# A post-norm attention and feed-forward layer on eight cores: the first v weights in two column halves, other orders at the start and end of attention, the last y half in two quarters

## The chip, the cores and the metric

The kernel runs on the 8 cores of one Trainium2 chip, one batch element of 2048 tokens per core, with no exchange between cores. The metric is the device time of the slowest core in microseconds, as a median over runs.

## The reference

What one core computes for its `x` [2048, 1024], cut to what matters (16 heads of 64, 8 chunks of 256 tokens; attention stays within a chunk; one expert, the last of 8, is computed for all tokens and scaled by its router probability):

```python
q, k, v = split(x @ Wqkv.T)                     # heads of 64
lam = sigmoid(relu(log(pos + 1) @ Wl1.T + bl1) @ Wl2.T + bl2)   # per head and token
scores = einsum('bhnqd,bhnkd->bhnqk', qc, kc) * scale * lam     # lam over k
out = einsum('bhnqk,bhnkd->bhnqd', softmax(scores), vc) @ Wout.T + bout
x = layernorm(x + out)
h = gelu(x @ W1[7] + b1[7])
y = (h @ W2[7] + b2[7]) * softmax(x @ Wr.T)[:, 7:8]
return layernorm(x + y)
```

## The kernel before

Each engine has a program of its own, written out by hand in the order in which it issues; the engines meet only through counting semaphores (`wait_ge`, `then_inc`). There is no scheduler: an instruction that waits holds up everything behind it on its engine.

**Start.** `first_qk` on TensorE multiplies zeros (`zeros(n)`, 128x512 products of a cleared piece of `pex` into a bank that is not used yet) while the first weights travel, mixes in `lam_unit(0..3)` (small fp32 products for lam), and computes q and k of the first head pair as their weights and x chunks land. The DMAs that convert float32 to bf16 all go through one queue, GpSimd's, in the order of `gpsimd_program`: wq0, x chunk 2, wk0, x chunk 3, the first v weights (`wv_load(0)`: 2048 columns, twice the bytes of a q or k load), wq1, wk1, the second v weights, and so on. SyncE issues the small loads (`lc`, `sel`, the identity, `cst`). ScalarE computes the table of h1 for lam (Ln, then Relu, which needs `lc`), then four sigmoids; VectorE splits lam into three bf16 parts (`lam_split(s)`, five instructions for each of four stretches s of 512 tokens).

**Attention.** 68 half steps, numbered i. With g = i // 2 and u = i - 2, an even half step does `score_pair(u // 2)` (two units of scores, one head pair and one chunk each), lam rows, q of pair g, a transpose of probabilities (`p_transpose`), k of pair g; an odd one a transpose, a v unit (`v_unit(g + 1)`), and the product with v (`av_pair`), where some carry a unit of the output projection (`wo_unit`). VectorE takes the row maxima of both score units (`row_max`), copies the transposed probabilities out (`pt_out`), copies k out times lam, and takes reciprocals; ScalarE does the exponentials and copies q, v and the av product out; GpSimd scales the probabilities and adds `bout` to x (`add_bout`). `lam_split(1..3)` stand in half steps 1, 3 and 5 of VectorE; the first use of split 1 is in half step 16. PSUM is full: bank `b6_ps` takes q and v units in turn, `tr_ps` the transposes, so each unit waits until the one before has been copied out.

**Feed-forward.** `h_unit(gi, f)` multiplies 512 tokens with 128 columns of W1 (8 products of 512 columns, `n = 32 gi + f`, one of four score banks each, so `h_unit` n waits for gelu n - 4); `y_unit` multiplies 128 tokens with half the columns of W2 (32 products). The first four h units stand among the last half steps. VectorE adds y to x, takes the statistics and normalises (`ln2_tile`); SyncE stores each half of a tile.

## Time and profile before

| | |
|---|---|
| median of 3 runs | 778.22 us (777.69 to 779.69) |
| the profiled execution's own time | 776.68 us |
| its span on the slowest core (core 2) | 775.2 us |
| spans of the 8 cores | 772.4 to 775.2 us |
| TensorE busy | 752.1 us (97%) |
| VectorE, ScalarE, GpSimd busy | 42%, 43%, 28% |

The time counts the slowest core from launch to end; the span runs from a core's first to its last instruction. A busy TensorE is one on which a product is in flight, whatever it computes: the zeros of the start count too.

### The profile page before, as it was taken

How to read it: one execution, taken by the hardware profiler on the slowest of the kernel's cores; microseconds unless marked ns; L12 is line 12 of the kernel's file. 1: busy time of each engine (PE TensorE's matmuls, PEld its weight loads, DVE VectorE, ACT ScalarE, POOL GpSimd, SP SyncE). 2: the span in 40 equal slices, each digit the busy share in tenths (PEclk: the TensorE clock that was granted, in tenths of full speed). 3: DMA queues.
4: the chain of work that ended last, by engine and by line, in shares of the span. 5: the costliest groups of instructions: out<-in, count | busy, mean ns of one | idle time of the engine just before them, and what ended most of it. 6: DMA issues, size and time to landing. Idle time of an engine off the chain costs nothing.

```text
span 775.2 us, 13128 instructions; the slowest of 8 cores (772.4 to 775.2 us)
## 1 busy us (share of the span) xinstructions
PE 752.1 (97%) x4207; PEld 361.7 (47%) x4284; DVE 325.4 (42%) x624; ACT 335.6 (43%) x850; POOL 216.0 (28%) x395
## 2 busy tenths in 40 slices
PE   7999999999999999999999999999999999999996
PEld 2555555545554554444444444444444444444442
DVE  3675666666666667354054400145200253100333
ACT  5677767777777676423311244200233100334010
POOL 8254876666666667330000000000000000000000
PEclk9999999999999999999999999999999999999999
DMA  8999797779766679899811200012200022100021
GB/s 156 171 162 174 139 170 125 128 138 152 146 125 132 104 151 257 255 154 292 261 55 55 81 28 0 2 55 82 81 1 1 1 84 80 55 1 1 29 81 55
DMA packets 38226, 81.76 MB, mean 105 GB/s; under 512 B 12944, under 2 KB 13072, under 8 KB 37008
## 3 DMA queue, kind: packets, MB, share of 16 engines
q0 software_dynamic: 14688, 28.84, 25.8%
q1 hardware_dynamic: 23328, 51.55, 21.6%
q10 hardware_dynamic: 144, 0.52, 0.4%
q8 instruction: 37, 0.61, 0.3%
q14 instruction: 29, 0.24, 0.1%
HBM read 90.60 MB, written 30.41 MB: 156 GB/s over the span
## 4 chain that ended last, share of the span: by engine, by line
PE 92%; issue 2%; DVE 2%; ACT 1%; DMA 1%; POOL 0%; DVEq 0%; ACTq 0%; POOLq 0%
PE b_ps L424 40%; PE sc_ps L424 31%; PE av_ps L424 10%; PE tr_ps L424 7%; PE tr_ps L591 3%; DMA lc_sb<-lc 1%; ACT pex L855 1%; DVE nm L968 1%; POOL pex L377 0%; PE tr_ps L441 0%; DVE pts L964 0%; DVE lamrow L983 0%; DVE lamq L988 0%; DVE lamq L986 0%; ACT x1bf L830 0%
## 5 line engine op out<-in xcount | busy, mean ns | idle before, releaser
L424 PE MATMUL sc_ps<-x1T,w1r 128*128 128x512 bf16 x750 | 167.8, 379 | 2.3 <-ACT hT L850 1.3
L850 ACT ACTIVATE hT<-sc_ps,cst_sb 128x512 bf16<-128x512 f32 x128 | 87.5, 687 | 173.2 <-PE sc_ps L424 173.1
L377 POOL TENSOR_SCALAR pex<-pex,rr 128x256 bf16<-128x256 bf16 x256 | 119.2, 481 | 105.9 <-DVE rr L939 105.7
L855 ACT ACTIVATE pex<-sc_ps,nm 128x256 bf16<-128x256 f32 x256 | 118.4, 489 | 18.1 <-DVE nm L968 16.6
L424 PE MATMUL b_ps<-xT,wqkvT 128*128 128x512 bf16 x510 | 120.7, 379 | 4.8 <-issue 4.5
L424 PEld LDWEIGHTS sc_ps<-x1T,w1r 128*128 128x128 bf16 x768 | 74.7, 98 | 90.2 <-issue 1.7
L424 PE MATMUL b_ps<-w2sb,hT 128*128 128x512 bf16 x502 | 111.3, 379 | 0.5
L1077 DVE SCALAR_TENSOR_TENSOR xres<-bbc,p,xres 128x1024 f32<-128x1024 f32 x16 | 20.5, 1280 | 155.1 <-ACT xres L899 155.1
L968 DVE TENSOR_REDUCE nm<-sc_ps 128x4 f32<-128x1024 f32 x64 | 74.9, 1211 | 11.3 <-PE sc_ps L424 10.9
L424 PEld LDWEIGHTS b_ps<-w2sb,hT 128*128 128x128 bf16 x512 | 50.0, 98 | 60.5
L424 PEld LDWEIGHTS b_ps<-xT,wqkvT 128*128 128x128 bf16 x512 | 48.4, 98 | 50.9 <-issue 1.9
L899 ACT ACTIVATE xres<-xres,nmr,rstd 128x1024 f32<-128x1024 f32 x16 | 19.4, 1234 | 116.3 <-DMA xres<-z1d 116.3
L424 PE MATMUL b_ps<-woT,aoT 128*128 128x512 bf16 x254 | 60.2, 379 | 0.2 <-issue 0.2
L424 PE MATMUL b_ps<-wqkvT,xT 128*128 128x512 bf16 (+1 forms) x272 | 58.6, 360 | 0.3 <-ACT qT L869 0.3
L424 PE MATMUL tr_ps<-w2sb,hT 128*128 128x512 bf16 x250 | 56.4, 379 | 0.3
L855 ACT ACTIVATION_READ_ACCUMULATOR pex<-sc_ps,nm 128x1 f32 x256 | 56.6, 221 | 0.0
L424 PE MATMUL av_ps<-w2sb,hT 128*128 128x512 bf16 x252 | 56.3, 379 | 0.2
L964 DVE COPY pts<-tr_ps 128x1024 bf16<-128x1024 bf16 x64 | 43.8, 685 | 29.9 <-PE tr_ps L591 29.9
L424 PE MATMUL sc_ps<-x1T,w1f 128*128 128x512 bf16 x250 | 55.6, 379 | 0.4 <-issue 0.2
L591 PEld LDWEIGHTS tr_ps<-identbf,pex 128*128 128x128 bf16 x512 | 33.6, 98 | 18.0 <-issue 4.3
L591 PE MATMUL tr_ps<-identbf,pex 128*128 128x128 bf16 x512 | 39.0, 219 | 2.1 <-DVE pts L964 1.2
L424 PEld LDWEIGHTS av_ps<-w2sb,hT 128*128 128x128 bf16 x256 | 25.1, 98 | 30.2
(111 smaller groups left out, 619.0 us busy)
## 6 DMA issues: line engine op xcount, KB each, us to landing
w1img<-w POOLq DMA_DIRECT2D x32, 256.0 KB, 5.5
xres<-z1d SPq DMA_DIRECT2D x16, 512.0 KB, 3.3
out<-xres SPq DMA_DIRECT2D x32, 256.0 KB, 2.4
w1r<-w1img SPq DMA_DIRECT2D x3, 2048.0 KB, 18.7
xring<-x SPq DMA_DIRECT2D x10, 512.0 KB, 5.9
z1d<-xring SPq DMA_DIRECT2D x10, 512.0 KB, 5.5
w2img<-w POOLq DMA_DIRECT2D x20, 256.0 KB, 4.7
w2sb<-w2img SPq DMA_DIRECT2D x5, 1024.0 KB, 15.9
```

The costliest lines, as they stand in the source:

```text
L377: k = e.tensor_scalar(q, q, rr[:, (u % 2) * 4 + j:(u % 2) * 4 + j + 1], 1.0, ALU.mult, ALU.mult)
L424: return e.matmul(out, lhsT, rhs, start=start, stop=stop, skip_group_check=True)
L591: i = e.transpose(tr_ps[:, d:d + 128], pex[:, o:o + 128], identbf[:, :])
L850: e.activation(hT[:, f * 512:f * 512 + 512], sc_ps[:, (n % 4) * 512:(n % 4) * 512 + 512], AF.Gelu, bias=cst[:, f:f + 1], scale=1.0).then_i ...
L855: return e.activation(pex[:, (u % 4) * 1024 + j * 256:(u % 4) * 1024 + j * 256 + 256], sc_ps[:, (u % 2) * 1024 + j * 256:(u % 2) * 1024 + ...
L899: e.activation(xf(t), xf(t), AF.Identity, bias=nmr[:, t:t + 1], scale=rstd[:, t:t + 1]).then_inc(sem["x1id"], 1)
L964: e.tensor_copy(pts[:, (v % 2) * 1024:(v % 2) * 1024 + 1024], tr_ps[:, :]).then_inc(sem["tr_out"], 1)
L968: e.tensor_reduce(nm[:, (u % 2) * 4:(u % 2) * 4 + 4], ap(sc_ps, 2048, 128, 0, (u % 2) * 1024, (256, 4), (1, 256)), AX.X, ALU.max, negate=T ...
L1077: e.scalar_tensor_tensor(xf(t), bbc[:, :], p, xf(t), ALU.mult, ALU.add).then_inc(sem["xb2"], 1)
```

## The change

- **v weights.** The first v load becomes two of half the columns each (`wv0_load(0)`, `(1)`), with semaphores `wv0` and `wv0b`; the weights lie in another order in memory, so that a half holds 128 columns for each of 8 slices of the contraction. `first_v(0)` and `first_v(1)` replace v units 0 and 1: each computes 128 columns for all four token blocks, 32 products of 128 columns, where before two units made 16 products of 256 columns each. `score_pair(0)` stands between the two. The v units 2 and 3 and those of later stretches read the weights through a strided view.
- **Start.** 26 zeros before `lam_unit(0)` and 5 behind it (before: 10 and 14); `lam_unit(2)` behind q(2, 3). ScalarE does all four Ln before it waits for `lc`. SyncE waits for `wv0b` before it issues `cst`.
- **lam.** `lam_split(1..3)` in half steps 7, 9 and 11 instead of 1, 3 and 5.
- **av.** `av_pair(4)` and its copy `av_out(4)` go from half step 13 to 14, behind the scores (on ScalarE behind the first two exponentials).
- **bout.** `add_bout(11)` in half step 59 instead of 61.
- **Last half steps.** `h_unit(0, 0)` ahead of `p_transpose(62)`, `h_unit(0, 1)` ahead of `p_transpose(63)`, `h_unit(0, 2)` ahead of `av_pair(31)`; on ScalarE gelu 0 to 2 ahead of `av_out(31)`, gelu 3 ahead of the last `ln1_act`.
- **End.** The last y half becomes two quarters of 256 columns (64 products of 256 columns instead of 32 of 512), each added and taken into the statistics by itself; the second half of the last tile is normalised and stored by ScalarE.

TensorE from the first zeros to q of the second pair (sc_ps<-h_57 is `lam_unit`, b_ps<-xT,wqkvT q and k, the rows with wqkvT,xT v). Before:

```order
L424 MATMUL av_ps<-pex 128x512 x10
L424 MATMUL sc_ps<-h_57,lc_sb 16x512
L424 MATMUL av_ps<-pex 128x512 x14
L424 MATMUL b_ps<-xT,wqkvT 128x512 x2
...
L424 MATMUL b_ps<-xT,wqkvT 128x512 x10
L424 MATMUL av_ps<-lamq,sel 128x512
L424 MATMUL b_ps<-wqkvT,xT 128x256 x16
L424 MATMUL tr_ps<-wqkvT,xT 128x256 x16
L424 MATMUL sc_ps<-kT,qT 128x256 x8
L424 MATMUL b_ps<-lamq,sel 128x512
L424 MATMUL b_ps<-xT,wqkvT 128x512 x16
```

And in the changed kernel, on the same engine and from the same place:

```order
L435 MATMUL av_ps<-pex 128x512 x26
L435 MATMUL sc_ps<-h_57,lc_sb 16x512
L435 MATMUL av_ps<-pex 128x512 x5
...
L435 MATMUL b_ps<-xT,wqkvT 128x512 x10
L435 MATMUL av_ps<-lamq,sel 128x512
L435 MATMUL b_ps<-wqkvT,xT 128x128 x16
L435 MATMUL tr_ps<-wqkvT,xT 128x128 x16
L435 MATMUL sc_ps<-kT,qT 128x256 x8
L435 MATMUL b_ps<-wqkvT,xT 128x128 x16
L435 MATMUL tr_ps<-wqkvT,xT 128x128 x16
L435 MATMUL b_ps<-lamq,sel 128x512
```

The first scores (sc_ps<-kT,qT) now stand behind half of the first v products instead of behind all of them, and 26 of the zeros ahead of the first `lam_unit`.

VectorE around half steps 7 to 9 of the changed kernel; in the kernel before, these five rows of `lam_split` (L1031 to L1038) stood in half steps 1, 3 and 5, and here a reciprocal followed the copy of `pts` at once:

```order
L1014 COPY pts<-tr_ps 128x1024
L1031 CAST lamq<-lamrow 16x512
L1033 TENSOR_TENSOR lamrow<-lamrow,lamq 16x512
L1035 CAST lmid<-lamrow 16x512
L1036 CAST lamq<-lamrow 16x512
L1038 TENSOR_TENSOR lamq<-lamrow,lmid 16x512
L989 RECIPROCAL rr<-sm 128x4
L1018 TENSOR_REDUCE nm<-sc_ps 128x4 x2
```

The row maxima (L1018) of the next half step stand right behind the five rows that came.

ScalarE in the last half step (lnt and rstd are the first layer norm's root, L895 `av_out`, L830 `ln1_act`, L850 gelu). Before:

```order
L820 ACTIVATE lnt<-mv,posb 128x1
L822 ACTIVATE rstd<-lnt 128x1
L895 CAST aoT<-av_ps 128x512
L830 ACTIVATE x1bf<-xring,nmr,rstd 128x1024
L850 ACTIVATE hT<-sc_ps,cst_sb 128x512 x32
```

And in the changed kernel:

```order
L864 ACTIVATE lnt<-mv,posb 128x1
L866 ACTIVATE rstd<-lnt 128x1
L900 ACTIVATE hT<-sc_ps,cst_sb 128x512 x3
L945 CAST aoT<-av_ps 128x512
L900 ACTIVATE hT<-sc_ps,cst_sb 128x512
L874 ACTIVATE x1bf<-xring,nmr,rstd 128x1024
L900 ACTIVATE hT<-sc_ps,cst_sb 128x512 x28
```

Three gelus moved ahead of the last copy of the av product, a fourth ahead of the last `ln1_act`.

The diff, cut to its core:

```diff
@@ sync_program
+        e.wait_ge(sem["wv0b"], 16)
         e.dma_start(cst[:, :], cst_d.ap()).then_inc(sem["cst"], 16)
@@ gpsimd_program
+    def wv0_load(e, wh):
+        e.dma_start(wqkvT[:, 16384 + wh * 1024:16384 + wh * 1024 + 1024],
+                    bass.AP(wv_d, wh * 1024, [[2048, 128], [1, 1024]])).then_inc(sem["wv0b" if wh else "wv0"], 16)
-        wv_load(e, 0)
+        wv0_load(e, 0)
+        wv0_load(e, 1)
-            if i >= 17 and i % 4 == 1:
+            if i >= 17 and i % 4 == 1 and i < 61:
                 add_bout(e, (i - 17) // 4)
+            if i == 59:
+                add_bout(e, 11)
+            if i == 65:
+                add_bout(e, 12)
@@ first_qk
-            zeros(10)
+            zeros(26)
             e.wait_ge(sem["lc"], 16)
             lam_unit(0)
-            zeros(14)
+            zeros(5)
             ...
             lam_unit(1)
-            lam_unit(2)
             e.wait_ge(sem["x0c"], 2)
             q(2, 3)
+            lam_unit(2)
@@ tensor_program
+        def first_v(wh):
+            e.wait_ge(sem["wv0b" if wh else "wv0"], 16)
+            if wh == 0:
+                b6_bank(("v", 0))
+            for half in range(2):
+                bank = y_ps[0] if half else b6_ps
+                for t2 in range(2):
+                    for cc in range(8):
+                        o = 16384 + wh * 1024 + cc * 128
+                        i = mm(bank[:, t2 * 256 + wh * 128:t2 * 256 + wh * 128 + 128], xT_at(0, cc, (2 * half + t2) * 128, 128),
+                               wqkvT[:, o:o + 128], cc == 0, cc == 7)
+                if wh:
+                    i.then_inc(sem["v1_mm" if half else "b6_mm"], 1)
+        def y_last():
+            for qt in range(2):
+                if qt:
+                    e.wait_ge(sem["z2"], 29)
+                bank = y_ps[0] if qt else y_ps[3]
+                for f in range(32):
+                    o = W2_PLACE[f // 4] * 4096 + (f % 4) * 1024 + 512 + qt * 256
+                    i = mm(bank[:, 0:256], hT[:, f * 512 + 384:f * 512 + 512], w2sb[:, o:o + 256], f == 0, f == 31)
+                i.then_inc(sem["y_mm"], 1)
@@ half steps of TensorE
-            if 0 <= u < NU and not odd:
+            if 2 <= u < NU and not odd:
                 score_pair(u // 2)
+            if i == 14:
+                av_pair(4)
                 if g == 0:
-                    v_unit(0)
-                if g + 1 < NP:
+                    first_v(0)
+                    score_pair(0)
+                    first_v(1)
+                elif g + 1 < NP:
                     v_unit(g + 1)
             if i == 66:
                 wo_unit(23)
+                h_unit(0, 0)
                 p_transpose(62)
-                h_unit(0, 0)
             if i == 67:
+                h_unit(0, 1)
                 p_transpose(63)
-                h_unit(0, 1)
+                h_unit(0, 2)
                 av_pair(31)
-                h_unit(0, 2)
@@ vector_program
-            elif g < 3:
-                lam_split(e, g + 1)
+            elif 3 <= g < 6:
+                lam_split(e, g - 2)
@@ ln2_last (the last tile of ln2_tile)
+        for n in range(3):
+            w = 512 if n == 0 else 256
+            ...
+            e.scalar_tensor_tensor(x, (y_ps[2], y_ps[3], y_ps[0])[n][:, 0:w], p, x, ALU.mult, ALU.add).then_inc(sem["z2"], 1)
+            ...
+        e.bn_aggr(m, bns[:, 0:24]).then_inc(sem["mv2"], 1)
+        e.wait_ge(sem["rs2"], 4)
+        e.tensor_scalar(nr, m[:, 0:1], r, -1.0, ALU.mult, ALU.mult).then_inc(sem["nmr_l"], 1)
+        e.tensor_scalar(xf(15, 0), xf(15, 0), m[:, 0:1], r, ALU.subtract, ALU.mult).then_inc(sem["nrm2"], 1)
@@ scalar_program
+    def out_last(e):
+        e.wait_ge(sem["nmr_l"], 1)
+        e.activation(xf(15, 1), xf(15, 1), AF.Identity, bias=nmr[:, 0:1], scale=rs2[:, 1:2]).then_inc(sem["nrm_l"], 1)
+        e.wait_ge(sem["nrm_l"], 1)
+        e.dma_start(bass.AP(out_d, 15 * 128 * 1024 + 512, [[1024, 128], [1, 512]]), xf(15, 1)).then_inc(sem["out_l"], 16)
```

## Rows read from the trace of the kernel before

**Rows 1.** The first line of the profile's page

```profile
span 775.2 us, 13128 instructions; the slowest of 8 cores (772.4 to 775.2 us)
```

**Rows 2.** TensorE timeline, core 2, start: start us, us, instruction, [idle before]

```profile
8.31 1.86 PE L424 MATMUL sc_ps<-h,lc_sb 64*16 64x512 f32 x2 [1.89 <-ACT h L749]
...
10.11 5.49 PE L424 MATMUL av_ps<-pex 128*128 128x512 bf16 x14
...
15.43 0.59 PE L424 MATMUL b_ps<-xT,wqkvT 128*128 128x512 bf16 x2
...
19.70 2.33 PE L424 MATMUL b_ps<-xT,wqkvT 128*128 128x512 bf16 x10
...
22.55 1.91 PE L424 MATMUL b_ps<-wqkvT,xT 128*128 128x256 bf16 x16 [0.30 <-ACT qT L869]
...
26.90 3.62 PE L424 MATMUL b_ps<-xT,wqkvT 128*128 128x512 bf16 x16 [0.16 <-issue]
```

**Rows 3.** TensorE timeline, core 1, its first v unit

```profile
20.05 1.91 PE L424 MATMUL b_ps<-wqkvT,xT 128*128 128x256 bf16 x16 [1.18 <-DMA wqkvT<-wv]
```

**Rows 4.** DMA issues of x chunk 3, then the first v weights, by line: issue start, time to landing

```profile
L317 POOL DMA_DIRECT2D xT<-xt x1: 547/547/547, 3.9 to 3.9; - x1
...
DMA to landing us min/median/max: 14.5/14.5/14.5
...
L329 POOL DMA_DIRECT2D wqkvT<-wv x1: 557/557/557, 4.4 to 4.4; - x1
...
DMA to landing us min/median/max: 17.1/17.1/17.1
```

**Rows 5.** Groups by form, core 2: the transposes of 128 columns

```profile
L591 PE MATMUL tr_ps<-identbf,pex 128*128 128x128 bf16 x512 | 39.0, 219 | 2.1 <-DVE pts L964 1.2 <-POOL pex L377 0.9
```

**Rows 6.** VectorE timeline, core 2, half steps 3 to 12

```profile
31.39 0.38 DVE L981 CAST lamq<-lamrow 16x512 bf16<-16x512 f32 x1
...
34.92 2.32 DVE L968 TENSOR_REDUCE nm<-sc_ps 128x4 f32<-128x1024 f32 x2
...
42.94 2.33 DVE L968 TENSOR_REDUCE nm<-sc_ps 128x4 f32<-128x1024 f32 x2
...
55.29 0.18 DVE L939 RECIPROCAL rr<-sm 128x4 f32<-128x4 f32 x1
...
56.94 2.36 DVE L968 TENSOR_REDUCE nm<-sc_ps 128x4 f32<-128x1024 f32 x2 [1.48 <-PE sc_ps L424]
...
64.44 2.36 DVE L968 TENSOR_REDUCE nm<-sc_ps 128x4 f32<-128x1024 f32 x2 [1.47 <-PE sc_ps L424]
```

**Rows 7.** TensorE timeline, core 2, the same stretch

```profile
38.10 0.61 PE L591 MATMUL tr_ps<-identbf,pex 128*128 128x128 bf16 x8 [0.84 <-DVE pts L964]
...
46.12 0.61 PE L591 MATMUL tr_ps<-identbf,pex 128*128 128x128 bf16 x8 [0.34 <-DVE pts L964]
...
61.11 0.61 PE L591 MATMUL tr_ps<-identbf,pex 128*128 128x128 bf16 x8
...
71.76 0.63 PE L424 MATMUL av_ps<-pts,vtok 128*64 128x256 bf16 x8 [0.82 <-ACT vtok L887]
```

**Rows 8.** TensorE, then ScalarE timeline, core 2, last half steps

```profile
303.93 0.61 PE L591 MATMUL tr_ps<-identbf,pex 128*128 128x128 bf16 x8 [0.45 <-POOL pex L377]
...
314.75 3.61 PE L424 MATMUL sc_ps<-x1T,w1r 128*128 128x512 bf16 x16 [1.31 <-ACT hT L850]
...
311.37 1.24 ACT L830 ACTIVATE x1bf<-xring,nmr,rstd 128x1024 bf16<-128x1024 f32 x1 [1.70 <-PE tr_ps L441]
...
312.63 1.28 ACT L850 ACT_TABLE_LOAD   x1
```

**Rows 9.** VectorE timeline, core 2, the end

```profile
768.56 0.75 DVE L1081 SCALAR_TENSOR_TENSOR xres<-b_ps,p,xres 128x512 f32<-128x512 f32 x1 [5.29 <-PE b_ps L424]
...
769.48 0.69 DVE L1085 BATCH_NORM_STATS2 bns<-xres 128x6 f32<-128x512 f32 x1 [0.17 <-DVE xres L1081]
...
771.28 1.00 DVE L1097 TENSOR_SCALAR xres<-xres,mv,rs 128x512 f32<-128x512 f32 x2 [0.79 <-ACT rs L837]
```

More of the change, by code:

```diff
@@ L29 @@
 SEM_NAMES = (
-    "cst", "lc", "c_id", "bout_in", "b2_in", "pos", "iota", "logpos", "h1", "small",
+    "cst", "lc", "c_id", "bout_in", "b2_in", "pos", "iota", "logpos", "h1", "small", "nmr_l", "nrm_l", "out_l",
     "lam_mm", "lam", "lam0", "lsplit", "c_sel", "warm", "x0c", "l0_mm", "l0_out", "v1_mm", "v1_out", "ln_set",
@@ L36 @@
 ) + tuple(f"wq{j}" for j in range(8)) + tuple(f"wk{j}" for j in range(8)) \
-  + tuple(f"wv{n}" for n in range(4)) + tuple(f"wo{n}" for n in range(4)) \
+  + ("wv0b",) + tuple(f"wv{n}" for n in range(4)) + tuple(f"wo{n}" for n in range(4)) \
   + tuple(f"xt{b}{n}" for b in range(2) for n in range(4)) \
@@ L267, in sync_program @@
         for t in range(NT):
-            for jh in range(2):
+            for jh in range(2 if t < NT - 1 else 1):
                 e.wait_ge(sem["nrm2"], 2 * t + jh + 1)
@@ L703, in tensor_program @@
                 wo_unit(WO_BY_HS[i])
-            if 0 <= u - 2 < NU and (u - 2) % 2 and i < 65:
+            if 0 <= u - 2 < NU and (u - 2) % 2 and i < 65 and i != 13:
                 av_pair((u - 2) // 2)
@@ L746, in scalar_program @@
         e.activation(h1[:, 0:512], iota[:, :], AF.Ln, bias=posb[0:64, 0:1], scale=1.0).then_inc(sem["logpos"], 1)
-        e.wait_ge(sem["lc"], 16)
-        e.wait_ge(sem["logpos"], 1)
-        e.activation(h1[:, 0:512], h1[:, 0:512], AF.Relu, bias=bl1col, scale=wl1col).then_inc(sem["h1"], 1)
         for s in range(1, 4):
             e.activation(h1[:, s * 512:s * 512 + 512], iota[:, :], AF.Ln, bias=posb[0:64, s:s + 1], scale=1.0).then_inc(sem["logpos"], 1)
+        e.wait_ge(sem["lc"], 16)
         e.wait_ge(sem["logpos"], 4)
-        for s in range(1, 4):
+        for s in range(4):
             e.activation(h1[:, s * 512:s * 512 + 512], h1[:, s * 512:s * 512 + 512], AF.Relu,
@@ L769, in scalar_program @@
                 rstd_rows(e, LN1_BY_HS[i])
+            if i == 67:
+                for n in range(3):
+                    gelu(e, n)
             if not odd and 0 < g < NP:
@@ L792, in scalar_program @@
                 exp_part(e, u, 3).then_inc(sem["ex"], 1)
-            if 0 <= u - 2 < NU and (u - 2) % 2:
+            if 0 <= u - 2 < NU and (u - 2) % 2 and i != 13:
                 av_out(e, (u - 2) // 2)
@@ L796, in scalar_program @@
                 rstd_rows(e, LN1_BY_HS[i])
+            if i == 67:
+                gelu(e, 3)
             if i in LN1_BY_HS:
                 ln1_act(e, LN1_BY_HS[i])
-            if i == 67:
-                for n in range(4):
-                    gelu(e, n)
         for gi in range(4):
@@ L813, in scalar_program @@
                     rstd_out(e, 12 + tt)
+                if gi == 3 and tt == 3:
+                    out_last(e)
                 if tt < 2:
@@ L1078, in ln2_tile @@
         e.wait_ge(sem["xb2"], t + 1)
+        if t == NT - 1:
+            return ln2_last(e, p)
         for jh in range(2):
@@ L1097, in ln2_tile, with ln2_last @@
             e.tensor_scalar(xf(t, jh), xf(t, jh), m[:, 0:1], r, ALU.subtract, ALU.mult).then_inc(sem["nrm2"], 1)
+    def ln2_last(e, p):
+        m, r, nr = mv2[:, 2:4], rs2[:, 1:2], nmr[:, 0:1]
+        e.wait_ge(sem["mv2"], 15)
+        for n in range(3):
+            w = 512 if n == 0 else 256
+            c0 = 1024 + (0, 512, 768)[n]
+            e.wait_ge(sem["y_mm"], 31 + n)
+            x = xres[:, c0:c0 + w]
+            e.scalar_tensor_tensor(x, (y_ps[2], y_ps[3], y_ps[0])[n][:, 0:w], p, x, ALU.mult, ALU.add).then_inc(sem["z2"], 1)
+            e.wait_ge(sem["z2"], 31 + n)
+            for c in range(w // 256):
+                k = n + 1 if n else c
+                k = e.bn_stats(bns[:, k * 6:k * 6 + 6], xres[:, c0 + c * 256:c0 + c * 256 + 256])
+            k.then_inc(sem["bn2"], 1)
+        e.wait_ge(sem["bn2"], 33)
+        e.bn_aggr(m, bns[:, 0:24]).then_inc(sem["mv2"], 1)
+        e.wait_ge(sem["rs2"], 4)
+        e.tensor_scalar(nr, m[:, 0:1], r, -1.0, ALU.mult, ALU.mult).then_inc(sem["nmr_l"], 1)
+        e.tensor_scalar(xf(15, 0), xf(15, 0), m[:, 0:1], r, ALU.subtract, ALU.mult).then_inc(sem["nrm2"], 1)
     with nc.Block() as block, nc.allow_low_precision(
@@ L1147 @@
         "wv": np.ascontiguousarray(np.concatenate([
-            wqkv[2 * C:2 * C + 512].reshape(2, 256, 8, 128).transpose(0, 3, 2, 1).reshape(2, 128, 2048),
+            wqkv[2 * C:2 * C + 512].reshape(2, 2, 128, 8, 128).transpose(0, 4, 1, 3, 2).reshape(2, 128, 2048),
             wqkv[2 * C + 512:].reshape(512, 2, 4, 128).transpose(1, 3, 2, 0).reshape(2, 128, 2048)], axis=0)),
```

24 lines of the change are left out of this document (13 added, 11 removed).

## Prediction

> **What bounds the kernel now.** I read the page first: TensorE is busy for 97% of the span, so what a change can win is TensorE's idle time, time in which it multiplies zeros, and what lies behind its last product. The spans of the cores go from 772.4 to 775.2 us [rows 1], with the same program; the time is that of the slowest, core 2, so the change is costed there. The timeline of TensorE shows where the cores differ. On core 2 it multiplies zeros until 15.6, starts q at 15.43, the last ten products of q and k at 19.70, v at 22.55 and q of the second pair at 26.90 [rows 2]. On core 1 v starts at 20.05, after 1.18 us of waiting for its weights [rows 3]: 2.5 us earlier, and its span is the 772.4. So what a core loses ahead of its first v unit it keeps to the end. Behind that point I looked on TensorE's timeline for idle time, and there is little: 0.84 and 0.34 us for `pts`, 0.82 for v's copy [rows 7], 0.45 for GpSimd and 1.31 for a gelu in the last half steps [rows 8]. Behind the last product stands a chain of VectorE and ScalarE, from 768.56 to about 772.3 [rows 9], and a store.
>
> **The start.** On core 2 x chunk 3 landed at 3.9 + 14.5 = 18.4 and the first v weights at 4.4 + 17.1 = 21.5 [rows 4]. They are neighbours in one queue, so the v load took 3.1 us of it, and its first half should land at 18.4 + 1.55 = 19.95, the second still at 21.5. TensorE can only use that if it is ahead. Before, the 14 zeros took 0.39 us each and the two products behind them 0.59 together, against 3.62 for 16 of the same size later (0.226) [rows 2]: most of the zeros ran at the lower of the clock's two levels (512 columns at 1.2 GHz are 0.427 us), the products behind them at 2.4 GHz. Products without a pause had begun at 8.31 with `lam_unit(0)` [rows 2], so the level had risen at 15.6 at the latest, 7.3 us on. The 26 zeros begin where the first ten do now, at about 2.0; if the rise takes as long again, 17 of them run at 0.427 until 9.3 and nine at 0.22, until about 11.3; `lam_unit(0)` takes about 0.95 at the upper level, five zeros 1.1: q starts at about 13.3. From there to the last ten products was 4.27 us (15.43 to 19.70), the same units: 17.6. From there to v was 2.85 us, ScalarE's copy of q included: v starts at 20.45, half a microsecond after its weights. The first scores then come 1.8 us into v instead of behind it, and ScalarE, VectorE and the exponentials start earlier by more than TensorE does. From v to q of the second pair was 4.35 us and contains the same arithmetic: 24.8 instead of 26.90. **Gain 2.1.**
>
> Bounds. If the half lands no earlier than the whole (21.5), v gains 1.05 only. The 64 products of 128 columns replace 32 of 256 (16 in 1.91 us, 0.119 each [rows 2]). The nearest row for 128 columns, with one weight load each, is a transpose: 0.219 for one [rows 5] and 0.61 for eight [rows 7], so (0.61 - 0.22) / 7 = 0.056 each and 64 x 0.056 = 3.6 against 3.8. At worst a narrow product takes as long as a wide one and 3.8 us are added. I take 0.056, since shape and weight load are the same. A rule speaks against it: the Trainium skill (TensorE: Matmul & The Clock Gate, Back-to-back issue gap) gives about 81 ns per product for sustained pairs of weight load and product at 128 columns; by it the 64 would take 5.2 us, an estimate, and the gain of the start would be 0.5. The transposes of this trace, pairs too, go at 56.
>
> Costed at nothing here: the extra DMA issue delays GpSimd's later loads by 0.56 us [rows 4], but these land 17 us and more after their issue and are held by the queue, not by it (without that cover 0.56). `cst` now waits on SyncE for 21.5 us; it is first needed by a gelu, whose table is loaded at 312.63 [rows 8], and behind it on SyncE stand only loads of half step 10 and later. The four Ln run while ScalarE would wait for `lc`; the zeros cover the later first Relu.
>
> **The middle.** `lam_split` with the reciprocal behind it takes 34.92 - 31.39 = 3.5 us of VectorE [rows 6]. In half steps 3 and 5 it made the row maxima late, and TensorE's transpose came 3.18 us behind them (34.92 to 38.10, 42.94 to 46.12), waiting 0.84 and 0.34 [rows 6, 7]. In half steps 7, 9 and 11 VectorE has only 1.48 us of idle time ahead of the row maxima [rows 6]: the maxima come 3.5 - 1.5 = 2.0 late, or 1.8 when the reciprocal is counted once. A transpose normally stands 4.17 behind them (56.94 to 61.11), so there is 1.0 of margin: the first split stalls TensorE by about 0.8. While the splits follow each other, VectorE's loop sets the period: 8.0 us from one pair of maxima to the next (34.92 to 42.94) against 7.5 (56.94 to 64.44), so 0.5 to 0.6 for each of the other two. Together 0.8 + 0.6 + 0.6 = 2.0. The split of half step 1, which cost nothing before, would now stand in front of the earlier first maxima; it goes there too. What goes away is 0.84 + 0.34, and the 0.82 of `av_pair(4)`: behind the scores, v's copy has half a microsecond more. But ScalarE is late there too, by the same VectorE loop, so I leave 0.2 of that wait. Sum: 2.0 lost and 1.8 won, **loss 0.2.** Bounds: a win of 2.0 if the splits fit, a loss of 3 x 2.0 - 1.8 = 4.2 if each shows its whole lateness. I take the row that shows splits one after another.
>
> **The last half steps.** The transpose that waited 0.45 for GpSimd now has an h unit of 1.7 us ahead of it; that product needs only exponentials which were done before. The 1.31: `h_unit` 4 waits for gelu 0, which stood behind `ln1_act`, itself held 1.70 us by a transpose, and behind a table load of 1.28 [rows 8]. Now the table load needs only the first h unit, done some 8 us before `h_unit` 4. **Gain 1.8.** Late next is the copy of the last av product, behind three gelus; `wo_unit(24)` waits for it, but two h units (3.5 us) stand ahead of that. Bounds 0 and 2.1 (the drains of two transposes besides). `add_bout(11)`: GpSimd is not the bound; 0, at most 0.45, a wait of the size seen.
>
> **The end.** 64 products of 256 columns for 32 of 512: 64 x 0.119 = 7.6 at most against 32 x 0.226 = 7.2; with overlap about 0.1 is lost. Behind the last product, 0.75 (add) and 0.69 (statistics) for 512 columns [rows 9] become those for 256. If half of each were saved it would be 0.72, with a fixed part for each instruction about 0.5. The two normalisations took 1.00 in a row; now one goes to ScalarE, where 1024 columns take 1.24 [rows 8], so half of it some 0.65, behind a small extra VectorE instruction (about 0.15) and a semaphore: no gain. **Gain 0.4.**
>
> **Sum.** 2.1 - 0.2 + 1.8 + 0.4 = 4.1: span 775.2 to 771.1, the profiled execution's 776.68 to 772.6. The median of the runs shown, 778.22, lies 1.54 above that execution, so I forecast 778.22 - 4.1 = 774.1. No change to be told apart here is 0.3%, 2.3 us: 775.9 to 780.6.
>
> **Rivals.**
> - *The start stays with the DMAs.* The half lands as late as the whole. For it: core 1 waits for v weights already. Against: the landings follow each other at even distance. Gain of the start about 1: 778.2 - 3.0 = 775.2. Chance 0.12.
> - *The narrow products are slow,* 0.08 each, between the transposes and the wide ones, because every one needs a weight load: 64 x 0.08 = 5.1, 1.5 more than counted, 778.2 - 2.6 = 775.6. For it: no row shows a stream of such products, only eight at a time. Chance 0.05. The Trainium skill's rule named above is of this size.
> - *The splits turn into the new wait.* Each shows its whole 2.0 us; for it speaks that three stand in successive steps where VectorE idles only 1.48. Middle -4.2: 778.2 - 0.1 = 778.1, no change. Half of that still leaves 776.1. Chance 0.12.
> - *The end of attention gives nothing,* because ScalarE's or VectorE's new order holds the next h unit: 778.2 - 2.3 = 775.9. Chance 0.06.
> - *The clock falls in the start* (the other side). TensorE, now ahead of its data, waits for wk0, chunk 3 and the v half, and runs from q to the second pair at the lower level. Its work there is about 10.5 us at the upper level, so 10.5 more, some 1 of it inside waits: start -7.4, total +5.4, 783.6. From 8 of these 10.5 us on, the kernel is slower by 0.3%. Against: on core 1 the v products right behind a wait of 1.18 ran 16 in 1.91, the upper level [rows 3], and the waits that I find are shorter. Chance 0.04.
>
> **How the numbers follow.** The forecast has 0.61; its own range is 772.5 to 775.5, by 0.5 for each of start and end and 0.7 for the middle. The first two rivals and the one on the end of attention lie at 775.2 to 775.9, just on the faster side; the upper end of the range takes them in, 776.2. Downwards, the bounds of the middle and of the last half steps (2.2 and 0.3) are taken in half way: 771.6. Faster: 0.61 + 0.12 + 0.05 and half of the next two rivals' 0.18 (rounded down by what I have not seen), 0.84; same 0.12; slower 0.04.
>
> **What would show it.** Right: on the slowest core v starts at about 20.4 and q of the second pair at about 24.8; three waits of 0.5 to 0.8 for `pts` in half steps 9, 11 and 13 and none in 5 and 7; no wait for a gelu ahead of `h_unit` 4, none for GpSimd ahead of the transpose in half step 66; about 6.2 us from the last product to the end of the span instead of 6.7. Wrong: 32 narrow products in clearly more than 1.9 us; v at 21.5 behind a DMA; waits for `pts` near 2.0; 512-column products at 0.43 us behind the zeros.

## The result, and the profile after

| | median, us | runs | ratio to before, 95% interval |
|---|---|---|---|
| before, beside the change's first runs | 777.73 (776.24 to 779.69) | 20 | |
| the change, first runs | 774.51 (772.85 to 779.93) | 20 | 0.9963 (0.9952 to 0.9974) |
| the change, a later round | 772.87 (772.78 to 773.11) | 5 | 0.9951 (0.9938 to 0.9964) |

The change is faster by 0.37%, 2.9 us, in its first runs, and by 0.49%, 3.8 us, in the later round (0.0049 x 776.57). The intervals of the two ratios overlap. The ratios leave out executions in which one die ran at a lower clock for much of the time; the medians, also those further down, count them. The forecast was 4.1 us, 774.1, with a range of 771.6 to 776.2. That 774.51 lies only 0.4 from it is in part luck: the kernel before came out at 777.73 and not at the 778.22 from which the forecast was taken off. Two losses were not seen, a wait for W2 and a wait behind late loads of x; both stand in the traces below.

The profile of the first runs shows where to look. Spans and mean granted clock by core:

```profile
core 2: 769.8 us, clock 1.000
core 3: 772.3 us, clock 0.999
core 4: 770.2 us, clock 0.999
core 5: 772.4 us, clock 0.999
core 6: 778.3 us, clock 0.994
core 7: 771.6 us, clock 0.997
```

Before, the slowest core had 775.2 [rows 1]. Now seven cores lie at 769.8 to 772.8, where the forecast had the slowest at 771.1, and one is 5.5 us behind them. Six of the 20 runs have a core at 774 us or more, not always the same one; only the profiled run has a trace that says why.

**The start.** TensorE on core 3, whose start is the slowest of this profile, and the issue and landing of its two loads of first v weights:

```profile
9.52 1.03 PE L435 MATMUL sc_ps<-h,lc_sb 64*16 64x512 f32 x2
10.48 1.25 PE L435 MATMUL av_ps<-pex 128*128 128x512 bf16 x5
12.13 0.59 PE L435 MATMUL b_ps<-xT,wqkvT 128*128 128x512 bf16 x2 [0.40 <-DMA wqkvT<-wqk]
...
16.92 2.32 PE L435 MATMUL b_ps<-xT,wqkvT 128*128 128x512 bf16 x10
...
21.00 1.05 PE L435 MATMUL b_ps<-wqkvT,xT 128*128 128x128 bf16 x16 [1.55 <-DMA wqkvT<-wv]
21.89 1.06 PE L435 MATMUL tr_ps<-wqkvT,xT 128*128 128x128 bf16 x16
...
25.44 3.62 PE L435 MATMUL b_ps<-xT,wqkvT 128*128 128x512 bf16 x16
...
L335 POOL DMA_DIRECT2D wqkvT<-wv x2: 557/562/567, 4.4 to 4.9; - x2
...
DMA to landing us min/median/max: 16.4/16.7/17.1
```

These rows answer to [rows 2, 4]. The 26 zeros take 7.5 us here (2.01 to 9.52), and 7.1 to 8.7 by core, where the forecast had 9.3: fewer of them ran at the lower level. The five zeros take 0.25 us each or less and the products behind them run at the upper level. q starts at 12.13 (15.43 on the slowest core before) and the last ten products at 16.92, 0.7 ahead of the forecast; but then TensorE waits 1.55 us for the first half of the weights, which lands at 4.4 + 16.4 = 20.8 (the forecast had 19.95) with the second behind it at 22.0. So the start is now held by the landing, and the slowest q of the second pair begins at 25.44 instead of 26.90: a gain of 1.5 here and, in the later round, where it begins at 25.02, of 1.9. The narrow products go at (21.89 - 21.00) / 16 = 0.056 us, as the transposes did. The Trainium skill (TensorE: Matmul & The Clock Gate) has about 81 ns at 128 columns for a stream of pairs of weight load and product (section Back-to-back issue gap), and 55.6 for back-to-back products at 2.4 GHz (section Wait — 56ns, not 53.3ns?); the pairs of this trace go at the second.

**The middle.** Every wait of TensorE from 49 to 71 us on core 2:

```profile
50.26 0.61 PE L614 MATMUL tr_ps<-identbf,pex 128*128 128x128 bf16 x8 [0.51 <-DVE pts L1014]
58.40 0.61 PE L614 MATMUL tr_ps<-identbf,pex 128*128 128x128 bf16 x8 [0.48 <-DVE pts L1014]
66.54 0.61 PE L614 MATMUL tr_ps<-identbf,pex 128*128 128x128 bf16 x8 [0.48 <-DVE pts L1014]
69.14 0.61 PE L435 MATMUL sc_ps<-kT,qT 64*128 64x256 bf16 x8 [0.27 <-ACT pex L905]
```

Three waits for `pts`, in half steps 9, 11 and 13, as forecast. `av_pair(4)` waits no more, where it had waited 0.82 [rows 7]; the scores ahead of it wait 0.27 for exponentials.

**The last half steps** on core 2: there is no wait for a gelu and one fewer for GpSimd. Product follows product from 298.88 to the fifth h unit at 309.98, where [rows 8] had 0.45 and 1.31:

```profile
298.88 1.90 PE L435 MATMUL b_ps<-woT,aoT 128*128 128x512 bf16 x8
300.62 1.89 PE L435 MATMUL sc_ps<-x1T,w1r 128*128 128x512 bf16 x8
302.35 0.61 PE L614 MATMUL tr_ps<-identbf,pex 128*128 128x128 bf16 x8
...
309.98 3.62 PE L435 MATMUL sc_ps<-x1T,w1r 128*128 128x512 bf16 x16
```

**The end** (VectorE, core 2), which answers to [rows 9]. From the start of the last add to the end of the span it is now 769.8 - 763.87 = 5.9 us; before, on the same core, 775.2 - 768.56 = 6.6:

```profile
760.37 0.48 DVE L1159 SCALAR_TENSOR_TENSOR xres<-b_ps,p,xres 128x256 f32<-128x256 f32 x1 [1.89 <-PE b_ps L435]
...
763.87 0.48 DVE L1159 SCALAR_TENSOR_TENSOR xres<-tr_ps,p,xres 128x256 f32<-128x256 f32 x1 [2.48 <-PE tr_ps L435]
```

**What is new** stands on core 6, in the first y unit (the first line is from the kernel before, on the same core, where 16 products follow each other without a wait):

```profile
379.34 3.62 PE L424 MATMUL tr_ps<-w2sb,hT 128*128 128x512 bf16 x16
...
376.71 1.89 PE L435 MATMUL tr_ps<-w2sb,hT 128*128 128x512 bf16 x8
379.50 1.89 PE L435 MATMUL tr_ps<-w2sb,hT 128*128 128x512 bf16 x8 [0.90 <-DMA w2sb<-w]
...
388.42 1.86 PE L435 MATMUL tr_ps<-w2sb,hT 128*128 128x512 bf16 x4 [4.01 <-DMA w2sb<-w2img]
```

and in busy time, granted clock, DMA share and GB/s by stretch:

```profile
384.00:388.40 4.40, 0.41 (x2) 0.01 (x1) 0.73 (x3) 0.30 (x1) 0.00 (x0) 0.88 0.96 353
388.40:392.30 3.90, 3.66 (x9) 1.50 (x11) 1.28 (x1) 2.48 (x2) 0.00 (x0) 0.50 0.19 75
392.30:399.00 6.70, 6.70 (x27) 2.83 (x27) 1.45 (x2) 0.00 (x0) 0.00 (x0) 0.86 0.01 2
```

TensorE waits 4.9 us for W2 and then runs at 0.50 of its clock (1.2 GHz): four products take 1.86 us, against 1.02 at the upper level (the first row of the copy run below). Cores 5 and 7 wait 1.05 and 0.68; in the profile of before no core waited here. TensorE came to this unit on core 6 at 376.71, before at 379.34, 2.6 us earlier; the last weights landed at 388.4, before at 363.9 + 18.7 = 382.6 at the latest. Part of it is on GpSimd: its twelve W2 loads stand behind the bias adds of tiles 14 and 15, which wait for x, and start at 330.7 (before 327.5).

A second new wait stands at 330 to 332 us, in a unit of the output projection: TensorE waits for VectorE to free a bank, 1.22 us on core 1, 1.16, 0.29 and 0.47 on cores 3, 5 and 7, and on no core before. GpSimd's bias adds of tiles 14 and 15 come late, since they wait for x, and fall on VectorE's small instructions of a layer norm; two of these take 2.06 and 1.93 us instead of about 0.2, and end at 327.45 and 330.59, where the two adds end at 327.43 and 330.58. So the late adds hold up VectorE, and VectorE holds up TensorE. Core 1, TensorE, GpSimd and VectorE:

```profile
332.37 1.89 PE L435 MATMUL b_ps<-woT,aoT 128*128 128x512 bf16 x8 [1.22 <-DVE xring L1059]
...
325.08 2.35 POOL L430 TENSOR_TENSOR xres<-xres,bbc 128x1024 f32<-128x1024 f32 x1 [14.48 <-DMA xres<-x]
...
325.39 2.06 DVE L1084 SCALAR_TENSOR_TENSOR lnt<-lnt,rstd 128x1 f32<-128x1 f32 x1
```

Together with 0.62 us of waiting for the second v weights, core 1 loses 2.1 us between q of the second pair and the first y unit; it is the slowest core but for core 6.

### The profile page after: what moved, and what is told of

It is laid out like the page before. It is cut to its first block, busy times and chain, and to the rows that moved or that the text cites. A ratio compares the mean times of both kernels' runs of the same rounds, so it can differ in the third digit from the quotient of the medians.

```text
span 778.3 us, 13278 instructions; the slowest of 8 cores (769.8 to 778.3 us)
## 1 busy us (share of the span) xinstructions
PE 753.4 (97%) x4278; PEld 365.8 (47%) x4355; DVE 327.4 (42%) x627; ACT 335.7 (43%) x851; POOL 217.2 (28%) x396
## 4 chain that ended last, share of the span: by engine, by line
PE 88%; DMA 5%; issue 2%; DVE 2%; ACT 2%; POOL 0%; DVEq 0%; ACTq 0%; SPq 0%; POOLq 0%
PE b_ps L435 39%; PE sc_ps L435 29%; PE av_ps L435 9%; PE tr_ps L435 7%; DMA w2sb<-w2img 3%; PE tr_ps L614 3%; DMA wqkvT<-wqk 2%; ACT pex L905 1%; DVE nm L1018 0%; PE tr_ps L452 0%; DVE lamrow L1033 0%; DVE lamq L1038 0%; POOL pex L384 0%; DVE lamq L1036 0%; DVE lmid L1035 0%
## 5 line engine op out<-in xcount | busy, mean ns | idle before, releaser
L435 PE MATMUL b_ps<-w2sb,hT 128*128 128x512 bf16 (+1 forms) x503 | 107.9, 372 | 0.5
L1018 DVE TENSOR_REDUCE nm<-sc_ps 128x4 f32<-128x1024 f32 x64 | 74.9, 1212 | 8.6 <-PE sc_ps L435 8.3
L435 PE MATMUL tr_ps<-w2sb,hT 128*128 128x512 bf16 (+1 forms) x283 | 61.1, 370 | 5.2 <-DMA w2sb<-w2img 4.0
L435 PE MATMUL b_ps<-wqkvT,xT 128*128 128x512 bf16 (+2 forms) x288 | 58.9, 349 | 0.2 <-ACT qT L919 0.2
L435 PE MATMUL av_ps<-w2sb,hT 128*128 128x512 bf16 x250 | 58.1, 388 | 0.5 <-issue 0.2
L1014 DVE COPY pts<-tr_ps 128x1024 bf16<-128x1024 bf16 x64 | 43.9, 685 | 31.2 <-PE tr_ps L614 31.2
L435 PEld LDWEIGHTS tr_ps<-w2sb,hT 128*128 128x128 bf16 x288 | 28.3, 98 | 35.9 <-issue 6.3
```

The lines of the kernel that those rows point to most:

```text
L435: return e.matmul(out, lhsT, rhs, start=start, stop=stop, skip_group_check=True)
L1014: e.tensor_copy(pts[:, (v % 2) * 1024:(v % 2) * 1024 + 1024], tr_ps[:, :]).then_inc(sem["tr_out"], 1)
L1018: e.tensor_reduce(nm[:, (u % 2) * 4:(u % 2) * 4 + 4], ap(sc_ps, 2048, 128, 0, (u % 2) * 1024, (256, 4), (1, 256)), AX.X, ALU.max, negate=T ...
```

## The experiments

Each time is the median of 4 to 11 runs, with its ratio to the kernel before on the same chip. The runs lie on three chips: start undone, end undone, the halved splits and W1 late on the first; the change again, middle undone, tail undone and both mends on the second; the rest on the third. Where no other is named, a difference is taken to the change's 0.9951 (second chip), times 776.6 us. Each ratio is uncertain by about 0.0012 on either side, so a difference of two by about 0.0017, 1.3 us; sizes below that are read from traces. For these I use the time from q of the second pair to the first y unit on a core without waits in between: it holds the middle and the last half steps and nothing of the start. It was 378.56 - 24.40 = 354.16 before (core 1), and is 375.46 - 23.46 = 352.00 in the change (core 3, later round). From there to the end of the span it is 393.84 and 393.54.

### The change again

No edit. Four theories of where the missing 1.2 us went run through the expectations: A, the wait for W2 is the kernel's own; B, the DMA engines are full and no order helps; C, single cores at a lower clock; D, a margin of a few us for W2 that holds or not with the transfers' rate on the occasion. The second wait, at the output projection, is in none of them.

> The change itself once more, unaltered, beside the other kernels of this round. In its first runs the median was 774.51 (ratio 0.9963), a third of the runs had one core at 774 to 778 us, and three cores of the profiled run waited for W2 at the first y unit. The first four experiments ran where no core waited for W2, with the parts undone or not. If the W2 wait belongs to the kernel (theory A), some runs here have a core with a span of 774 or more and the ratio is 0.996 again. If it hangs on how fast the weights come in on the occasion (theory D: the margin is a few us, and whether it holds is decided by the DMA rate of that chip at that time), the spans are all at 769.5 to 772.5 with no W2 wait, and the ratio is that of the forecast, 0.9945 to 0.995.

Measured: 0.9951 (0.9938 to 0.9964), spans 769.0 to 771.4, and only 0.22 and 0.34 us of waiting for W2 on two cores. So a wait of microseconds is not part of every execution, as theory D has it. Whether the chip or the moment decides was not separated; single waits came back on the third chip, 0.98 us on core 4 with the old zeros and 2.53 us on core 1 with v whole. Theory C fails on core 6 of the first profile, where the lower clock comes behind the wait. The wait of the output projection is still there on cores 2 and 5, 0.49 and 0.57 us, and core 2 is the slowest of this profile: it takes 352.85 us from q of the second pair to the first y unit where core 3 takes 352.00.

### Each part undone

Start undone: `zeros(10)` and `zeros(14)`, one load and one unit for the first v, scores behind it, and the rest of that part. End undone:

```diff
 if i == 66:
     wo_unit(23)
-    h_unit(0, 0)
     p_transpose(62)
+    h_unit(0, 0)
```

and likewise in half step 67, in ScalarE's gelus and in GpSimd's bias add (in the table: last half steps). Middle undone: `lam_split(e, g + 1)` for g below 3, `av_pair(4)` in its old place. Tail undone: no `y_last`, `ln2_last`, `out_last` (in the table: end).

> The changed kernel with the start put back (zeros 10 and 14, lam unit order, first v weights as one load and one unit, ScalarE's Ln order, SyncE's constants without a wait); the other parts stay. q of the second pair starts at 24.4 to 26.9 us again by core, slowest 26.9 (change: 25.4). Its waits for pts around half steps 1 to 3 (0.84 and 0.34) do not come back, since the splits stay late. The sum of the forecast: 774.5 + 2.1 = 776.6. Theory A: the late start also makes the W2 wait smaller, 775.3 to 775.8. If the start was worth only the 1.5 us that the slowest cores show: 776.0 without a W2 effect.

> The changed kernel with the orders of the last half steps put back (TensorE's and ScalarE's in half steps 66 and 67, GpSimd's bias add of tile 11 back in half step 61). The waits of before come back: 1.3 us for the gelu and 0.45 us for GpSimd on TensorE. Theory A: TensorE comes 1.8 us later to the first y unit, so that the W2 wait shrinks by up to that on the cores that have it, the runs above 776 go away, and the median is only 0.5 to 1.0 us above the change: 775.0 to 775.5 (0.9968). Theory B or C (the W2 wait is not what keeps the gain): the whole 1.8 us is lost, 776.3 (0.998).

> The change with the middle put back: lam splits in half steps 1, 3, 5 and the fifth AV pair ahead of the next scores again. The forecast gave this part a loss of 0.2 us (1.98 of new stalls at three places against 1.8 removed), so undoing it should change nothing beyond 0.5 us against the change in this round. The trace of the change shows 1.5 us of stalls from the splits and the wait of the fifth AV pair gone, so 0.84 + 0.34 + 0.6 to 0.8 us come back: time from q of the second pair to the end 745.5 + 0.3. A rival: in the new start, with the first scores between the halves of v, VectorE has its first row maxima 2 us earlier, so the early splits fit and only 0.8 us (AV pair) comes back: then this version is 0.7 us faster than the change.

> The change with the end put back (last y half as one product of 512 columns per block, last layer norm as in the other tiles, output by SyncE alone). From the last product to the end it took 6.7 us before and should take that again, against about 6.2 with the quarters, and 64 narrow products become 32 wide ones (7.0 us either way by the rate of 0.216 us per 512 columns and 0.11 per 256). Forecast: 0.4 us slower than the change in this round. If the quarters' extra instructions ate the gain: no difference.

| undone | median, us | ratio | worth of the part | forecast | in the trace |
|---|---|---|---|---|---|
| start | 774.25 | 0.9974 (0.9964 to 0.9983) | 1.8 | 2.1 | q of the second pair at 24.0 to 28.3 by core |
| last half steps | 774.54 | 0.9971 (0.9962 to 0.9981) | 1.6 | 1.8 | 378.10 - 23.95 = 354.15, so 2.15 |
| middle | 772.46 | 0.9953 (0.9941 to 0.9965) | 0.2 | -0.2 | 376.28 - 24.34 = 351.94, so -0.06 |
| end | 773.25 | 0.9956 (0.9943 to 0.9970) | 0.4 | 0.4 | 769.5 - 375.54 = 393.96, so 0.42 (0.35 on core 0) |

The worths sum to 4.0 and the change gave 3.8. Each term came out within 0.4 of the forecast, but each is uncertain by 1.3: for the middle and the end the timed difference could not tell it from nothing, and the traces do. The first two rows are compared across chips. Against W1 late, which ran beside them and waits nowhere for W2, they would be 2.3 and 2.1; against the change's first runs 0.9 and 0.6. With the middle undone the three waits of before are back (first three lines, core 3), and with the last half steps undone its two (last two, core 1):

```profile
35.07 0.61 PE L614 MATMUL tr_ps<-identbf,pex 128*128 128x128 bf16 x8 [0.83 <-DVE pts L1010]
43.08 0.61 PE L614 MATMUL tr_ps<-identbf,pex 128*128 128x128 bf16 x8 [0.34 <-DVE pts L1010]
68.72 0.63 PE L435 MATMUL av_ps<-pts,vtok 128*64 128x256 bf16 x8 [0.82 <-ACT vtok L933]
...
300.92 0.61 PE L610 MATMUL tr_ps<-identbf,pex 128*128 128x128 bf16 x8 [0.44 <-POOL pex L384]
...
311.77 3.61 PE L431 MATMUL sc_ps<-x1T,w1r 128*128 128x512 bf16 x16 [1.31 <-ACT hT L894]
```

0.44 + 1.31 are 1.75; of the other 0.4, 0.3 is that the work ahead of each wait runs out before the wait begins (a group of eight products takes 1.90 us to its end, and in a stream the next begins 1.74 behind its start; eight transposes 0.61 and 0.45). The forecast named such drains as its bound. The expectation that a later TensorE would lose less (theory A) is not shown: its number, 0.9968, is near the 0.9971 measured, but no core waited for W2 in these profiles, and the trace has the whole 2.15. With the start undone the slowest core begins the second pair's q at 28.3, where 26.9 was expected.

### Two parts of the start

Zeros old: `zeros(10)`, `lam_unit(0)`, `zeros(14)` in the changed start. V whole: the first v unit waits for both halves and runs in 256 columns, scores behind it.

> The change with 10 zeros ahead of the first lam unit and 14 behind it again, all else as changed. Forecast: on the slowest cores of before the zeros ran at 0.39 us until 15.6 and q started at 15.43; with the 26 zeros q starts at 11.6 to 12.8 on all cores. If the number of zeros ahead of the lam unit is what brings the start forward, q starts at 13 to 15.5 here on some cores, q of the second pair at 25.5 to 27 on the slowest, and most of the start's worth (start undone: 0.9974 against 0.9951) is lost: 0.9965 to 0.9975. If it is the half loads of v and the first scores between them: within 0.5 us of the change, 0.995.

> The change with the first v unit whole again: it waits for both halves of the weights, runs in products of 256 columns, and the first scores stand behind it; loads, zeros and orders stay. If TensorE is bound by the weights' landing (the change waits 0.2 to 1.5 us for the first half on most cores), v now starts 1.0 to 1.6 us later, where the second half lands, and q of the second pair 0.8 to 1.4 later than in the change (24.0 to 25.0): 25.0 to 26.4, ratio 0.9965. If narrow products cost more than wide ones, part of it comes back. If the halves land together: no difference (0.995).

Measured: 774.40, 0.9964 (0.9950 to 0.9978), and 774.10, 0.9965 (0.9953 to 0.9977). Each loses 1.0 to 1.1 us, which by itself is not clear of the 1.3; the traces show both. With the old zeros q of the second pair begins at 25.55 to 26.48 on three cores and at 23.46 to 24.57 on the other five, the change again's range; with v whole at 24.80 to 25.60 on seven, about 0.9 later in the median. With the old zeros TensorE on core 1 idles 1.03 us for `h` and the 14 zeros then take 0.41 each; q begins at 14.83 instead of 11.3 to 12.6:

```profile
7.46 1.86 PE L435 MATMUL sc_ps<-h,lc_sb 64*16 64x512 f32 x2 [1.03 <-ACT h L792]
9.26 5.74 PE L435 MATMUL av_ps<-pex 128*128 128x512 bf16 x14
14.83 0.59 PE L435 MATMUL b_ps<-xT,wqkvT 128*128 128x512 bf16 x2
```

With v whole, seven cores wait 1.35 to 2.19 us for the second half and run on at the upper level. Core 3 waits longer, begins q of the second pair at 28.01, and runs the products behind it at 0.65 and 0.69 of the clock, 2.84 us for what takes 1.91 (TensorE's row and two stretches):

```profile
21.99 2.84 PE L435 MATMUL b_ps<-wqkvT,xT 128*128 128x256 bf16 x16 [2.88 <-DMA wqkvT<-wv]
...
22.00:24.60 2.60, 2.60 (x16) 1.95 (x17) 0.00 (x0) 0.00 (x0) 0.00 (x0) 0.65 1.05 186
24.60:27.20 2.60, 2.60 (x18) 1.85 (x15) 0.00 (x0) 0.59 (x1) 0.00 (x0) 0.69 0.98 149
```

So the forecast's rival on a falling clock can happen, on one core of eight here. In the change no wait of the start is above 1.55 in the two profiles, and full rate follows each. Core 1's time with v whole is not the start's: it waits 2.53 us for W2 and ends at 773.3, beside core 3's 773.4.

### The splits in halves

```diff
-elif 3 <= g < 6:
-    lam_split(e, g - 2)
+elif 3 <= g < 9:
+    lam_split(e, (g - 1) // 2, (g - 1) % 2)
```

The diff is cut: the first stretch's split keeps both its parts in one place, and the function takes the part's number.

> The changed kernel with each of VectorE's three lam splits cut in two (three instructions in one half step, the last two in the next odd one: half steps 7 to 17 instead of 7, 9, 11). If the stalls of half steps 9, 11 and 13 (0.50, 0.48, 0.48 us for pts) come from a split of 3.2 us that is 0.5 us longer than VectorE's slack in a pair of half steps, they go to 0 and the time from the start of the second pair's q to the end falls by 1.5 us on an undisturbed core (745.5 to 744.0). Theory A of the W2 wait says that TensorE then comes another 1.5 us earlier to the first y unit and waits there more: median 773.8 to 774.5, hardly less than the change, with more runs above 775.5. Theory B says the whole 1.5 us arrives: 773.0. If the stalls come from the moved AV pair or the exps instead, nothing changes (774.5).

Measured: 770.49 us, 0.9928 (0.9915 to 0.9941), 1.8 us better than the change and 1.2 better than W1 late on the same chip. All three waits for `pts` are gone; from q of the second pair to the first y unit it is 373.61 - 23.77 = 349.84, which is 2.16 less than in the change. That is the forecast's 2.0 of loss, taken away by itself: theory B in the expectation, and more than its 1.5. The first part holds three of a split's five instructions, the second two. Scores now start every 7.5 us through these half steps (44.30, 51.79, 59.29 on core 1) instead of every 8.15 (44.91, 53.08, 61.22 on core 2 of the change's first profile). VectorE on core 1 shows why: the reciprocal comes at 44.92 and the row maxima at 45.01, 0.7 us behind the scores; with a whole split it came at 46.99 and the maxima at 47.08, 2.2 behind them.

```profile
43.08 0.42 DVE L1037 CAST lamq<-lamrow 16x512 bf16<-16x512 f32 x1
43.60 0.77 DVE L1039 TENSOR_TENSOR lamrow<-lamrow,lamq 16x512 f32<-16x512 f32 x1
44.48 0.52 DVE L1041 CAST lmid<-lamrow 16x512 bf16<-16x512 f32 x1
44.92 0.15 DVE L990 RECIPROCAL rr<-sm 128x4 f32<-128x4 f32 x1
45.01 2.31 DVE L1019 TENSOR_REDUCE nm<-sc_ps 128x4 f32<-128x1024 f32 x2
```

### W2 and the queue

W1 late: `w1_load(e, 2)` behind the x load of tile 15. Copy: 2 MB from `w1img` to an unused DRAM tensor in SyncE's queue ahead of the four W2 loads; and both together. Both mends: W1 late with the halved splits, no copy.

> The changed kernel with SyncE's third W1 load (2 MB, for h units 16 to 23) moved from ahead of the x loads of row tiles 14 and 15 to behind them; nothing else. Theory A (the part of the forecast gain that did not arrive is lost at the first y unit, where W2 lands no earlier than it did while TensorE comes about 4 us earlier): x of tile 15 lands some 8 to 10 us earlier, GpSimd's twelve W2 loads start at 315 to 322 instead of 326 to 331 and use the 6 us in which the core's DMA engines stand still there, no core waits for W2 (now 0.7 to 4.9 us on three cores), the runs above 775 go away, median about 773.3 against 777.7 (ratio 0.9943). Theory B (the DMA engines are full from 285 to 390 us, so the order changes nothing): the last W2 chunk lands as late as now, the wait stays, median 774.5 (0.996) with a third of the runs above 775.5. Theory C (the long runs are single cores at a lower clock for a reason of their own): no W2 wait left but still runs above 775.5.

> The change with one transfer more: a copy of 2 MB between two DRAM tensors that nobody reads, in SyncE's queue right ahead of its four W2 loads at 353 us; the computation is whole. In the undisturbed profiles the last W2 load lands at 376 to 383 us and its chunk is needed some 6.7 us behind the start of the first y unit (375.5 to 377.7), so 0 to 6 us of margin; 1 MB takes 3 to 5 us. Theory D (whether W2 is waited for is decided by the DMA rate, with a margin of a few us): every core now waits for w2sb in the first y unit, 2 to 10 us, as three cores did in the first runs of the change; behind a wait of some us the products run at the lower clock level (there four in 1.86 us instead of 0.9), which adds 1 to 3 us; time 776 to 784, ratio 0.999 to 1.01. If the W2 loads are not held by the queue (other DMA engines, or the copy is spread behind them), nothing changes: 0.995.

> The same extra copy, and the third W1 load behind the x loads of tiles 14 and 15. If the order of the W1 load buys margin for W2, since GpSimd's twelve loads start 6 us earlier and are out of the queue when SyncE's come, the waits for w2sb are 2 us or more shorter per core than with the copy alone, and the time 2 to 4 us less. If the queue is empty at 353 us anyway, the waits and the time are the same within 1 us, and the order of the W1 load is worth nothing.

> The change with the third W1 load behind the x loads of tiles 14 and 15 and the lam splits in two halves. Each alone gave 0.9944 and 0.9928. If the W1 order matters only where a core waits for W2, and none does here, both give no more than the split alone: 0.9925 to 0.9930, spans 766.5 to 768.5. If the W1 order has a worth of its own (fewer waits of the bias adds for x and so of VectorE's z1 halves): 0.991 to 0.992.

| | median, us | ratio | waits for W2 by core | GpSimd's W2 loads start |
|---|---|---|---|---|
| W1 late | 771.63 | 0.9944 (0.9930 to 0.9958) | none | 320.8 to 325.5 |
| copy | 787.80 | 1.0145 (1.0126 to 1.0163) | 8.3 to 11.8 | 326.1 to 328.0 |
| copy, W1 late | 785.79 | 1.0114 (1.0098 to 1.0130) | 8.0 to 9.5 | 319.7 to 324.4 |
| both mends | 769.99 | 0.9913 (0.9900 to 0.9926) | none | 316.8 to 322.9 |

The copy makes the wait appear on every core, as theory D says, and larger than expected (2 to 10 us, ratio up to 1.01). It shows that later weights are waited for; it does not show what made them late in the first runs. TensorE on core 0, with copy:

```profile
381.40 1.02 PE L439 MATMUL tr_ps<-w2sb,hT 128*128 128x512 bf16 x4 [0.79 <-DMA w2sb<-w2img]
384.76 1.02 PE L439 MATMUL tr_ps<-w2sb,hT 128*128 128x512 bf16 x4 [2.33 <-DMA w2sb<-w2img]
387.74 1.87 PE L439 MATMUL tr_ps<-w2sb,hT 128*128 128x512 bf16 x4 [1.95 <-DMA w2sb<-w2img]
395.23 1.87 PE L439 MATMUL tr_ps<-w2sb,hT 128*128 128x512 bf16 x4 [5.63 <-DMA w2sb<-w2img]
396.89 5.39 PE L439 MATMUL av_ps<-w2sb,hT 128*128 128x512 bf16 x16
```

Its waits sum to 10.7, and from the first y unit to the end it takes 14.8 us longer than core 0 in the change again (408.3 against 393.5), so some 4 us more are the lower level behind the waits: 16 products in 5.39 us instead of 3.6, and twice four in 1.87 instead of 1.02. With the W1 load behind the x loads, GpSimd's bias adds stop waiting so long for x, its W2 loads leave the queue earlier, and 2.0 us come back, so theory B, by which no order helps, falls here. The Trainium skill (DMA: Bandwidth & Descriptors, Queues, rings and completion order) gives SyncE's queue one ring on each DMA engine, and has each DMA engine take that ring's descriptors in their order. The trace agrees: the x loads of tiles 14 and 15 landed 18.6 to 25.8 us after issue in both mends, with the W1 load behind them, and 23.0 to 31.2 in the change again on the same chip, with it ahead.

Where nobody waits for W2 the worth of the W1 load's order is open. W1 late and the change differ by 0.0007, both mends and the halved splits by 0.0015, with intervals that overlap, and both pairs across chips. On one chip both mends is 3.0 us faster than the change again, of which the split's 2.16 is shown; and its 0.9913 lies in the 0.991 to 0.992 that the expectation had for an order with a worth of its own. What it could be worth is the wait of the output projection: that stands on two cores of the change again and three of tail undone, and on none of the three runs with W1 late; in both mends the bias adds come 6 to 8 us earlier than in the change again. But it is also missing in most runs without W1 late, so this is not shown. W1 late itself ran in a round without W2 waits and does not test theory A. Both mends is the fastest kernel of the study, 0.87% faster than before.

## Why the prediction was right, point by point

- *The start, 2.1.* Right in size (1.8 in time; 1.5 and 1.9 on the slowest cores) and in its two halves, the zeros and the weights' halves, of 1.0 to 1.1 each. Not right in what bounds it: on core 3 the first half landed at 20.8 where I had 19.95, while TensorE was 0.7 ahead of the forecast, since the zeros took 7.5 us and not 9.3. So there the weights bound the start and not TensorE, and q of the second pair is at 25.0 to 25.4 instead of 24.8. The first rival (the start stays with the DMAs) is true in part, at about a third of its price.
- *Narrow products at 0.056.* Right, and the rival at 0.08 falls. 64 of them and eight score products take 25.44 - 21.00 = 4.44 us.
- *The middle, 2.0 lost and 1.8 won.* Right, and shown twice: halving the splits gives 2.16 back, putting the old places back gives nothing. The three are nearly equal, about 0.65 each, not 0.8, 0.6 and 0.6. The rows show three waits that sum to 1.5; most of the other 0.6 is transposes that no longer overlap with what stands ahead of them, so a sum over waits would have been too small. The rival with 2.0 per split falls.
- *The last half steps, 1.8.* 2.15 in the trace, 1.6 in time. The rows of the waits were the right ones, and the drains that I had left as a bound arrived, so the term was 0.35 too small.
- *The end, 0.4.* Right: 0.3 to 0.4 in the traces.
- *Costed at nothing.* Nearly right where named: the later second v weights were waited for on two cores of the first profile, 0.62 and 0.60, close to the 0.56 given for a load without cover. What the list lacks are the transfers further on; "Late next" ended at `wo_unit(24)`. On core 6 TensorE comes 2.6 us earlier to the first y unit, 2.1 of it from the last half steps, behind 290 us, while the x loads were issued at 291.8 and 300.2 (before 292.0 and 300.1). So TensorE gains on them, and on the W2 loads behind them. The rows to look at were the landings of x and W2 against their first use; before, on core 6, the last chunk was there by 382.6 and needed at about 379.3 + 6.7 = 386.0. What W2 cost the first runs can only be estimated: without the six runs with a core of 774 us or more their median is 773.76, 0.75 less, if all six have this cause. The wait at the output projection cost up to 1.4 us on cores of the first profile and 0.5 or more on the slowest core of the later one. Why the transfers were so much slower on core 6 and on that occasion stays open.

## What to carry to other kernels

When a change brings an engine forward, list every transfer between there and the end whose issue is not brought forward with it, and compare landing with first use on every core; a margin that was never seen as a wait is the next wait. A late weight costs its wait and can cost the products behind it at the lower clock: 4 us on 10.7 with the copy on core 0, next to nothing on 2.53 us with v whole on core 1 (2.7 in all). A block of work that is longer than an engine's slack in one step is cut in pieces that fit, not only moved: here 3.2 us lengthened a step by 0.65, and two halves by nothing.
